# Pairwise products on one core: batch rows four to a partition, fields in ascending order, eight long chunks a tile

**Trace summary.** How to read it: one execution, slowest core, us unless ns; L and a number is a source line. 1 busy time by engine, 2 the same in 40 slices (tenths; PEclk the granted TensorE clock), 3 DMA queues, 4 the chain that set the end, 5 groups by cost and what they waited for, 6 DMA issues and landing times.

```text
span 258.9 us, 1530 instructions
## 1 busy us (share of the span) xinstructions
PE 64.4 (25%) x400; PEld 49.4 (19%) x400; DVE 219.3 (85%) x156; ACT 35.5 (14%) x85; POOL 0.7 (0%) x6
## 2 busy tenths in 40 slices
PE   2999970001894000005990000000000000000000
PEld 2778750001673000004760000000000000000000
DVE  0799999999999999999599999997499999993000
ACT  3444430002542000005440000000000000000000
POOL 1000000000000000000000000000000000000000
DMA  6999999999999999999999999999999999999995
GB/s 214 422 337 430 429 443 421 438 426 431 415 428 427 436 444 421 435 433 439 411 425 426 437 431 427 426 425 440 414 422 419 429 434 428 422 428 432 412 422 243
DMA packets 10228, 107.56 MB, mean 415 GB/s; under 512 B 1264, under 2 KB 1264, under 8 KB 2544
## 3 DMA queue, kind: packets, MB, share of 16 engines
q1 hardware_dynamic: 10080, 107.25, 98.4%
q10 hardware_dynamic: 144, 0.26, 0.4%
HBM read 5.28 MB, written 102.24 MB: 415 GB/s over the span
## 4 chain that ended last, share of the span: by engine, by line
DVE 58%; DMA 17%; issue 11%; PE 2%; DVEq 2%; SPq 0%; ACT 0%
DVE products L233 58%; DMA out_dram<-products 16%; DVEq L53 2%; PE xw_ps L147 1%; DMA w_twice<-w_dram 1%; PE xT_ps L137 1%; SPq L103 0%; ACT xw_sb L181 0%; SPq L115 0%; DVEq L221 0%; SPq L114 0%
## 5 line engine op out<-in xcount | busy, mean ns | idle before, releaser
L233 DVE TENSOR_TENSOR products<-xw_sb,x_sb 128x64 f32<-128x64 f32 (+12 forms) x156 | 219.3, 1480 | 15.9 <-DMA out_dram<-products 8.0
L147 PE MATMUL xw_ps<-w_twice,xT_sb 64*128 64x64 f32 x320 | 42.6, 428 | 2.1 <-ACT xT_sb L174 1.9
L137 PE MATMUL xT_ps<-ident,x_sb 128*128 128x128 f32 x80 | 25.4, 440 | 68.9 <-ACT x_sb L191 64.3
L147 PEld LDWEIGHTS xw_ps<-w_twice,xT_sb 64*128 64x128 f32 x320 | 36.6, 321 | 13.1 <-issue 7.8
L137 PEld LDWEIGHTS xT_ps<-ident,x_sb 128*128 128x128 f32 x80 | 12.7, 210 | 72.7 <-ACT x_sb L191 64.6
L181 ACT COPY xw_sb<-xw_ps 128x256 f32<-128x256 f32 x40 | 14.9, 372 | 27.0 <-PE xw_ps L147 27.0
L174 ACT COPY xT_sb<-xT_ps 128x256 f32<-128x256 f32 x40 | 14.7, 372 | 10.1 <-PE xT_ps L137 9.8
L191 ACT COPY x_sb<-x_early 128x512 f32<-128x512 f32 x2 | 1.2, 618 | 62.1 <-DVE products L233 62.1
L193 ACT COPY x_sb<-x_early 128x2048 f32<-128x2048 f32 x2 | 3.8, 1896 | 0.0
L174 ACT ACT_TABLE_LOAD x1 | 1.3, 1283 | 1.2 <-PEq L250 1.2
L125 POOL TENSOR_SCALAR_AFFINE_SELECT ident<-ident 128x128 f32<-128x128 f32 x1 | 0.3, 293 | 0.2 <-POOL ident L122 0.2
## 6 DMA issues: line engine op xcount, KB each, us to landing
out_dram<-products SPq DMA_DIRECT2D x8, 1152.0 KB, 20.5
out_dram<-products SPq DMA_DIRECT2D x4, 2304.0 KB, 18.4
out_dram<-products SPq DMA_DIRECT2D x4, 2208.0 KB, 20.8
out_dram<-products SPq DMA_DIRECT2D x4, 2080.0 KB, 20.2
out_dram<-products SPq DMA_DIRECT2D x4, 2016.0 KB, 17.9
out_dram<-products SPq DMA_DIRECT2D x4, 1952.0 KB, 19.7
out_dram<-products SPq DMA_DIRECT2D x4, 1824.0 KB, 19.2
out_dram<-products SPq DMA_DIRECT2D x4, 1728.0 KB, 17.6
```

Of the source, the lines that this page charges most:

```text
L137: last = nc.tensor.transpose(xT_ps[n % 2][:, k, :], x_sb[:, half, at:at + P], ident[:, :])
L147: last = nc.tensor.matmul(xw_ps[n % 2][:, side, pair * dim:(pair + 1) * dim], xT_sb[d_rows, n % 2, pair, :], w_twice[d_rows, :], start=Tru ...
L233: last = nc.vector.tensor_tensor(products[:, slot, at:at + later * dim].rearrange("p (j e) -> p j e", e=dim), xw_sb[:, half, i * dim:(i + ...
```

**Old kernel.**

- time, median of 3: 260.64 us (260.51 to 260.68)
- span of the profiled execution: 258.9 us
- VectorE busy: 219.3 us (85%), 156 instructions
- TensorE busy: 64.4 us (25%)
- ScalarE busy: 35.5 us (14%)
- HBM read, written: 5.28 MB, 102.24 MB
- DMA mean: 415 GB/s, 10,228 packets

**Task.**

```python
# r_inputs: (512, 40, 64) float32, w: (64, 64) float32
_I, _J = np.triu_indices(40, k=1)          # 780 pairs, i < j
xw = jnp.einsum('bfd,de->bfe', inputs, w)
p = xw[:, PAIR_I, :] * inputs[:, PAIR_J, :]
return p.reshape(B, -1)                    # (512, 49920) float32, 102 MB
```

**Patch.** Partition p now holds rows 4p to 4p+3, so x of a partition is one piece of 40 KB in memory, loaded in place by three transfers; the output is written with the same rows. Fields go in ascending order, in 8 chunks a tile of 39, 75, 105, 126, 135, 129, 105 and 66 pairs (a pair is 256 bytes in a partition), in 4 slots that have tensors of their own at multiples of 256 bytes. xw_sb holds one tile; ScalarE waits, before it writes a group, until the last chunk that read the group in the tile before is done. The loops take one tile a turn, and TensorE's is written out. The w loads move from SyncE to ScalarE.

```diff
@@ -18,13 +10,13 @@
 BANK = 512
 PAIR = 2
 GROUP = 4
-HIGH_GROUPS = 2
+EARLY_GROUPS = 2
 DMA_DONE = 16
-HALVES = 2
-SLOTS = 8
-CHUNK_FIRST = [32, 29, 26, 23, 20, 17, 14, 12, 10, 8, 6, 4, 3, 2, 1, 0]
+LINE = 256
+CHUNK_FIRST = [0, 1, 3, 6, 10, 15, 21, 28]
+SLOTS = 4
 def rec_pair_products(nc: bass.Bass, x: bass.AP, w: bass.AP, out: bass.AP):
@@ -32,27 +24,28 @@
     tiles = batch // P
     groups = fields // GROUP
     row = fields * dim
-    rounds = tiles // HALVES
-    assert batch == rounds * HALVES * P and fields == groups * GROUP and PAIR * dim == P
+    assert batch == tiles * P and fields == groups * GROUP and PAIR * dim == P
     def pair_start(i):
         return i * (fields - 1) - i * (i - 1) // 2
-    chunk_end = [fields - 1] + CHUNK_FIRST[:-1]
-    chunks = list(zip(CHUNK_FIRST, chunk_end))
+    chunks = list(zip(CHUNK_FIRST, CHUNK_FIRST[1:] + [fields - 1]))
     chunk_pairs = [pair_start(end) - pair_start(first) for first, end in chunks]
-    slot_pairs = max(chunk_pairs)
+    group_last_chunk = [max(c for c, (first, _) in enumerate(chunks) if first <= min(g * GROUP + GROUP, fields - 1) - 1)
+                        for g in range(groups)]
     uses = len(chunks) // SLOTS
-    assert len(chunks) == uses * SLOTS and CHUNK_FIRST[-1] == 0
-    x_rows = x.rearrange("b f d -> b (f d)")
-    high = (groups - HIGH_GROUPS) * GROUP * dim
+    assert len(chunks) == uses * SLOTS
+    slot_pairs = [max(chunk_pairs[s::SLOTS]) for s in range(SLOTS)]
+    x_rows = x.rearrange("(p t) f d -> p (t f d)", t=tiles)
+    out_rows = out.rearrange("(p t) c -> p (t c)", t=tiles)
+    out_row = out.shape[1]
+    early = EARLY_GROUPS * GROUP * dim
     with ExitStack() as ctx:
         def sbuf(name, shape):
-            return ctx.enter_context(nc.sbuf_tensor(name, shape, F32))
+            return ctx.enter_context(nc.sbuf_tensor(name, shape, F32, align_bytes=LINE))
         def psum(name, shape):
             return ctx.enter_context(nc.psum_tensor(name, shape, F32))
@@ -62,25 +55,20 @@
         ident = sbuf("ident", [P, P])
         w_twice = sbuf("w_twice", [P, dim])
-        x_sb = sbuf("x_sb", [P, HALVES, row])
-        x_early = sbuf("x_early", [P, (tiles - HALVES) * row])
-        xw_sb = sbuf("xw_sb", [P, HALVES, row])
+        x_sb = sbuf("x_sb", [P, tiles * row])
+        xw_sb = sbuf("xw_sb", [P, row])
         xT_sb = sbuf("xT_sb", [P, 2, GROUP // PAIR, P])
-        products = sbuf("products", [P, SLOTS, slot_pairs * dim])
+        products = [sbuf(f"products{s}", [P, slot_pairs[s] * dim]) for s in range(SLOTS)]
         xT_ps = [psum(f"xT_ps{n}", [P, GROUP // PAIR, P]) for n in range(2)]
         xw_ps = [psum(f"xw_ps{n}", [P, PAIR, BANK]) for n in range(2)]
         ident_zeroed = sem("ident_zeroed")
         ident_ready = sem("ident_ready")
         w_landed = [sem("w_landed0"), sem("w_landed1")]
-        x_high_ready = [sem(f"x_high_ready{h}") for h in range(HALVES)]
-        x_low_ready = [sem(f"x_low_ready{h}") for h in range(HALVES)]
-        x_early_landed = sem("x_early_landed")
+        x_first_early_landed = sem("x_first_early_landed")
+        x_first_late_landed = sem("x_first_late_landed")
+        x_rest_landed = sem("x_rest_landed")
         turned = sem("turned")
         turned_copied = sem("turned_copied")
         projected = sem("projected")
@@ -90,30 +78,22 @@
         block = ctx.enter_context(nc.Block())
-        def load_x_high(eng, t):
-            eng.dma_start(x_sb[:, t, high:row], x_rows[t * P:(t + 1) * P, high:row]).then_inc(x_high_ready[t], DMA_DONE)
-        def load_x_low(eng, t):
-            eng.dma_start(x_sb[:, t, 0:high], x_rows[t * P:(t + 1) * P, 0:high]).then_inc(x_low_ready[t], DMA_DONE)
         @block.sync
         def _(sp):
-            for h, landed in enumerate(w_landed):
-                sp.dma_start(w_twice[h * dim:(h + 1) * dim, :], w).then_inc(landed, DMA_DONE)
-            load_x_low(sp, 0)
-            for t in range(1, HALVES):
-                load_x_high(sp, t)
-                load_x_low(sp, t)
-            sp.dma_start(x_early.rearrange("p (t c) -> p t c", c=row),
-                         x_rows[HALVES * P:batch, :].rearrange("(t p) c -> p t c", p=P)).then_inc(x_early_landed, DMA_DONE)
-            with sp.Fori(0, tiles) as t:
+            sp.dma_start(x_sb[:, 0:early], x_rows[:, 0:early]).then_inc(x_first_early_landed, DMA_DONE)
+            sp.dma_start(x_sb[:, early:row], x_rows[:, early:row]).then_inc(x_first_late_landed, DMA_DONE)
+            sp.dma_start(x_sb[:, row:tiles * row], x_rows[:, row:tiles * row]).then_inc(x_rest_landed, DMA_DONE)
+            def store_tile(t):
                 for c, (first, end) in enumerate(chunks):
                     slot = c % SLOTS
-                    sp.wait_ge(chunk_ready, t * len(chunks) + (c + 1))
+                    sp.wait_ge(chunk_ready, t * len(chunks) + (len(chunks) + c + 1))
                     sp.nop(nofuse=True)
-                    sp.dma_start(out[bass.ds(t * P, P), pair_start(first) * dim:pair_start(end) * dim],
-                                 products[:, slot, 0:chunk_pairs[c] * dim]).then_inc(slot_free[slot], DMA_DONE)
+                    sp.dma_start(out_rows[:, bass.ds(t * out_row + pair_start(first) * dim, chunk_pairs[c] * dim)],
+                                 products[slot][:, 0:chunk_pairs[c] * dim]).then_inc(slot_free[slot], DMA_DONE)
+            with sp.Fori(0, tiles) as t:
+                store_tile(t)
             for slot in range(SLOTS):
                 sp.wait_ge(slot_free[slot], DMA_DONE * (uses * tiles + 1))
@@ -121,120 +101,107 @@
         def _(pool):
             nc.gpsimd.memset(ident[:, :], 0.0).then_inc(ident_zeroed, 1)
             pool.wait_ge(ident_zeroed, 1)
             nc.gpsimd.affine_select(out=ident[:, :], in_=ident[:, :], compare_op=ALU.not_equal, fill=1.0, base=0,
                                     pattern=[[-1, P]], channel_multiplier=1).then_inc(ident_ready, 1)
         @block.tensor
         def _(pe):
-            def turn(half, n):
-                g = groups - 1 - n
+            def turn(t, g):
                 for k in range(GROUP // PAIR):
                     at = (g * GROUP + k * PAIR) * dim
-                    last = nc.tensor.transpose(xT_ps[n % 2][:, k, :], x_sb[:, half, at:at + P], ident[:, :])
+                    last = nc.tensor.transpose(xT_ps[g % 2][:, k, :], x_sb[:, t * row + at:t * row + at + P], ident[:, :])
                 last.then_inc(turned, 1)
-            def project(t, n):
-                pe.wait_ge(turned_copied, t * groups + (n + 1))
+            def project(t, g):
+                pe.wait_ge(turned_copied, t * groups + (g + 1))
                 for f in range(GROUP):
                     pair, side = divmod(f, PAIR)
                     d_rows = slice(side * dim, (side + 1) * dim)
-                    last = nc.tensor.matmul(xw_ps[n % 2][:, side, pair * dim:(pair + 1) * dim],
-                                            xT_sb[d_rows, n % 2, pair, :], w_twice[d_rows, :], start=True, stop=True)
+                    last = nc.tensor.matmul(xw_ps[g % 2][:, side, pair * dim:(pair + 1) * dim],
+                                            xT_sb[d_rows, g % 2, pair, :], w_twice[d_rows, :], start=True, stop=True)
                 last.then_inc(projected, 1)
+            def tile_of_groups(t):
+                pe.wait_ge(x_first_early_landed, DMA_DONE)
+                for g in range(EARLY_GROUPS):
+                    turn(t, g)
+                for landed in w_landed:
+                    pe.wait_ge(landed, DMA_DONE)
+                for g in range(EARLY_GROUPS):
+                    project(t, g)
+                pe.wait_ge(x_first_late_landed, DMA_DONE)
+                turn(t, EARLY_GROUPS)
+                for g in range(EARLY_GROUPS, groups):
+                    if g + 1 < groups:
+                        turn(t, g + 1)
+                    project(t, g)
+                pe.wait_ge(x_rest_landed, DMA_DONE)
             pe.wait_ge(ident_ready, 1)
-            for landed in w_landed:
-                pe.wait_ge(landed, DMA_DONE)
-            with pe.Fori(0, rounds) as r:
-                for half in range(HALVES):
-                    t = r * HALVES + half
-                    pe.wait_ge(x_high_ready[half], r * DMA_DONE + DMA_DONE)
-                    for n in range(HIGH_GROUPS):
-                        turn(half, n)
-                    for n in range(HIGH_GROUPS):
-                        project(t, n)
-                    pe.wait_ge(x_low_ready[half], r * DMA_DONE + DMA_DONE)
-                    turn(half, HIGH_GROUPS)
-                    for n in range(HIGH_GROUPS, groups):
-                        if n + 1 < groups:
-                            turn(half, n + 1)
-                        project(t, n)
+            for t in range(tiles):
+                tile_of_groups(t)
         @block.scalar
         def _(act):
-            def copy_turned(t, n):
-                act.wait_ge(turned, t * groups + (n + 1))
```

(90 more changed lines are left out.)

**After the run.** Run time stayed within half a per cent, up by 0.32%.

The changed kernel took 261.49 us (261.36 to 261.59) against 260.64 us before: 1.0032 times, 95% interval 1.0021 to 1.0042. It became slower by 0.85 us, where 1.7 us of gain was forecast.

What follows compares the result with a forecast made beforehand. Stores bound the kernel. Fourth chunk ready near 31.3 us, 1.7 us to flowing data, 221.3 us for 95.1 MB and 2.8 us ragged end gave span 257.1 against 258.9; predicted time 258.9 us, range 256.3 to 261.5.

Steps and rivals of the forecast that it cites:

- a start of VectorE near 7.2 us: Start of the kernel: VectorE begins near 7.2 us, so the fourth chunk, 345 pairs in, is ready near 31.3 us.
- a little sooner: Start of the kernel: the x loads go out ahead of w and slightly earlier; 4.7 us had been lost there before.
- the forecast's own sum: Whole span: fourth chunk near 31.3 us, 1.7 us to flowing data, 221.3 us of transfer, 2.8 us ragged end: 257.1 us.
- VectorE's pace and the early chunks: First chunks: VectorE needs about 1.1 ns an element; the first three chunks drain by about when the fourth is ready, 31.3 us.
- The DMA engines run dry between the long first chunks: about 262 us: Early stores: a way to end slower, with the DMA engines lacking work between long chunks, about 262 us; slower had chance 0.23.
- The rate term: Steady stores: packets of twice the bytes raise the rate about 0.3%, from 428 to 429.5 GB/s, worth 0.8 us.
- Alignment and row stride: Stores: no row shows what aligned slots and wider stride change; a stride costing 1% of rate would give about 262 us.
- That stores bound the kernel: Whole kernel: DMA engines move some 430 GB/s, and VectorE's 15.9 us idle ends mostly on a store freeing a slot.
- one buffer of xw is refilled long before it is needed: Between tiles: a single xw buffer, in ascending order, is refilled early enough; no time was counted for it.
- a change pays only through the rate of the stores or the DMA time lost at the start and the end: Whole kernel: only store rate (0.8 us), start (4.7 us lost before) and ragged end (2.8 us) were considered.

**Why the prediction was wrong.**

**The main cause.** The w loads, 16 KB each, no longer go out ahead of x: ScalarE issues them while SyncE issues x. The second went out at 1.30 us and landed only at 9.65 us, VectorE's first product slid from 7.37 to 11.51 us, and with eight long chunks the DMA engines then ran dry between the first stores (253 GB/s from 13 to 20 us). Issuing only the last x load, of 3,840 KB, later, at 3.43 us in place of 1.67, with all else as changed, brought that w load in at 6.53 us, the first product at 8.39 us and the time from 261.49 to 258.24 us. When instead w went first and the small first x load shared the engines with the large ones, the first product came at 16.36 us and the time was 266.10. Between these three kernels time follows the start nearly one for one: 3.1 us sooner gave 3.25 us, 4.85 us later cost 4.6. It is not the start alone: with the last x load held until both w loads had landed, at 6.57 us, the first product came at 8.35 us, but the DMA engines had stood idle before, and the kernel took 260.50. Nor does a late start cost by itself: with 16 short chunks and a first product at 11.71 us it took 260.24.

**The step that failed: a start of VectorE near 7.2 us.** The prediction said that the x loads go out ahead of w "and a little sooner" and counted nothing for w. It took VectorE's start from the trace before, where w had gone first on its queue and landed in 2.9 us, and did not ask what the order does to w:

```profile
w_twice<-w_dram SPq DMA_DIRECT2D x2, 16.0 KB, 2.9
```

So the fourth chunk was ready at 35.28 us and not near 31.3. With that, the forecast's own sum gives a span of about 261.1 us in place of 257.1. The 259.6 measured is 1.5 us less, and by estimate two other terms of the sum make up for that. From the chunk being ready to its first stored packet took 1.06 us (35.28 to 36.34), where the forecast put 1.7. And the rate gained some 1.0 to 1.25 us more than forecast, as told below.

**VectorE's pace and the early chunks: right in kind.** The forecast had the first three chunks drained by about the time the fourth is ready, from a start at 7.2 us. From 8.4 us, with the last x load issued later, it nearly holds: 428 GB/s from 25 to 30 us and 383 from 30 to 35. From 11.5 us it does not: 312 in the first of these, 378 from 35 to 40. "The DMA engines run dry between the long first chunks: about 262 us" was named as the way to a slower kernel, and that is what happened, but for a reason that it did not name, the late w.

**The rate term was mis-sized.** The gain from packets of twice the bytes was put at 0.8 us, from two windows that differed by 2 GB/s. Halving the packets again, by two stores for each chunk and nothing else, cost 1.75 us, and 16 chunks in place of eight cost 2.05. The windows were the wrong rows for a fixed cost of 8 ns in some 470. By the packet records the DMA engines' busy time fell by 5.0 us in all (4.8 by the rounded shares). The stores took 237.4 us of each engine in place of 240.4: some 2.0 us are the packets, and 1.0 is what the kernel before saves when its buffers are aligned (239.4). Completion writes took 0.3 us less. The x pieces took 12.7 us in place of 14.5, but most of that goes with the late start: they took 13.7 in the run with the last x load issued later, where the first store, at 11.36 us, is again issued while x is under way.

**Alignment and row stride, which the prediction left open, are worth nothing in time.** The kernel before with aligned buffers alone took 260.50 us and rows 4p to 4p+3 alone 260.46, against 260.58 before; with the w loads on two queues, slots shifted off the boundary took 258.65 us against 258.58.

**That stores bound the kernel: right.** VectorE's busy time stayed at 219.2 to 219.4 us. That one buffer of xw is refilled long before it is needed was right too: after its start VectorE waited only for stores that free a slot, 11.1 us in all. But "a change pays only through the rate of the stores or the DMA time lost at the start and the end" hides that a late producer is such a loss: some 5.5 us more idle time of the DMA engines outweighed some 4.8 us less work.

**A kernel that beats both.** With the last x load issued after the small first one has landed, the changed kernel takes 258.24 us, 0.9908 of the kernel before.

**What to carry to other kernels.**

Where a small operand gates the first product, ask what is in the DMA queues beside it: issue it first, or issue the largest load a little later. Held too long, that load itself becomes the loss: issued at 3.43 us it gave 258.24 us, at 6.57 us, when w had landed, 260.50. Long chunks save a fixed cost for each packet, but with a producer only some 8% faster than the stores (VectorE made 102.24 MB in 219.3 us, 466 GB/s, against some 430) they need an early start; short chunks forgive a late one. For a DMA-bound kernel, compare busy and idle DMA time from the queues' shares, not only GB/s: here less work and more waiting nearly cancelled.

**What the runs showed of the hardware.**

A small load on one engine's queue does not pass large ones on another's: beside x loads of 1,024 and 3,840 KB, 16 KB took 8.3 us and 256 KB took 11.9 us. In the packet records of the changed kernel the second w load, issued at 1.30 us, starts its first piece at 5.39 us, when the pieces of the 1,024 KB load are nearly through. Its last pieces start in groups at 6.6 to 7.0 and 7.8 to 8.2 us. The groups lie some 1.15 us apart, which fits one 30,720-byte x piece (1,138 ns) between two of them; the records do not name the engine. The Trainium skill (DMA: Bandwidth & Descriptors, section "Queues, rings and completion order") says that an engine serves its queues in turn, a packet at a time, where a packet is typically 9 to 17 descriptors. The trace agrees with the turns, but beside the 30,720-byte pieces they look like turns of a single piece.

A stored piece costs about 8 ns beyond its bytes at 27.2 GB/s, from 9,216 to 34,560 bytes. Slots 128 bytes off a multiple of 256 raised the DMA share by 0.4% of the span without moving the end. For the first four stores of the changed kernel, the first packet started 0.83 to 0.86 us after the issue.
